# Normalizing the last group's keys and queries separately, and another order of three products in an eight-core transformer kernel

### Which function is being tuned?

```python
def _L1_ffn_ref(x, gate_w, gate_b, w1, b1, w2, b2):
    ...
    def body(acc, p):
        w1e, b1e, w2e, b2e, ce = p
        h = jax.nn.relu(xf @ w1e + b1e)
        y = h @ w2e + b2e
        return (acc + y * ce[:, None], None)
    ...
def _l2norm(x):
    return x * jax.lax.rsqrt(jnp.sum(x * x, -1, keepdims=True) + EPS)
def _forward(x, ...):
    h = _rmsnorm(_layernorm(x, ln1_g, ln1_b), rms_in_w)
    q = _causal_conv_silu(h @ Wq, conv_q_w).reshape(b, t, H, Kd)
    k = _causal_conv_silu(h @ Wk, conv_k_w).reshape(b, t, H, Kd)
    v = _causal_conv_silu(h @ Wv, conv_v_w).reshape(b, t, H, Vd)
    q = _l2norm(q) * Kd ** (-0.5)
    k = _l2norm(k)
    g = -jnp.exp(A_log) * jax.nn.softplus(h @ Wa + dt_bias)
    beta = jax.nn.sigmoid(h @ Wb)
    o = _gated_delta_rule(q, k, v, g, beta)
    ...
```

### What was edited?

OWN's keys and queries are squared, summed, rooted and multiplied one after the other, each as 16 columns, and no longer as one set of 32. TensorE turns OWN's keys between the two halves of the convolution of Q, and its queries between the halves of the convolution of V. ScalarE squares the keys between the silus of Q and V. VectorE sums the keys' squares between the series' terms (15, 13, 11) and (9, 7, 5, 3), the queries' after the series, and multiplies both ahead of `vector_last`. In `down` of the top-2 mixtures the product with `hl` comes last of the three.

```diff
--- before.py
+++ after.py
@@ -66,12 +66,13 @@
         self.eng.wait_ge(self.sem, self.mark(ins))
 
 
-def three_products(pe_nc, out, left, right, start=True, stop=True, skip=False):
+def three_products(pe_nc, out, left, right, start=True, stop=True, skip=False, low_last=False):
 
 
 
     (lh, ll), (rh, rl) = left, right
-    for n, (a, b) in enumerate(((lh, rh), (lh, rl), (ll, rh))):
+    order = ((lh, rh), (ll, rh), (lh, rl)) if low_last else ((lh, rh), (lh, rl), (ll, rh))
+    for n, (a, b) in enumerate(order):
         ins = pe_nc.tensor.matmul(out, a, b, start=(start and n == 0), stop=(stop and n == 2),
                                   skip_group_check=skip)
     return ins
@@ -1074,7 +1075,8 @@
                         pe.wait_ge(y_used, n - 1)
                     cols = slice(c * D, (c + 1) * D)
                     ins = three_products(nc, psum[:, YB[n % 2], :], (w2h[e % DEPTH][:, cols], w2l[e % DEPTH][:, cols]),
-                                         (hh[:, n % 2, c, :], hl[:, n % 2, c, :]), start=(c == 0), stop=(c == FC - 1))
+                                         (hh[:, n % 2, c, :], hl[:, n % 2, c, :]), start=(c == 0), stop=(c == FC - 1),
+                                         low_last=True)
                     if c == FC - 1:
                         ins.then_inc(y_ready, 1)
 
@@ -1397,9 +1399,15 @@
 
             return psum[:, TB if g else first.bank, :]
 
-        def normed(g):
-
-            return slice(0, 32) if g == OWN else slice(16, 32)
+        NORMS = [(g, K) for g in range(GROUPS)] + [(OWN, Q)]
+
+        def norm_at(g, c):
+
+            return NORMS.index((g, c)) + 1
+
+        def columns_of(c):
+
+            return slice(16, 32) if c == K else slice(0, 16)
 
         decays = Decays(sb, sem, nc, psum, M, TB)
 
@@ -1447,23 +1455,20 @@
                     v.tensor_scalar(parts(g)[:, :, 0:CONV - 1], parts(g - 1)[:, :, GW:GW + CONV - 1].bitcast(F32),
                                     M.keep[:, g:g + 1], None, ALU.mult).then_inc(halo_ready, 1)
 
-                def sums(g):
-
-                    dve.wait_ge(sq2_ready, g + 1)
-                    v.tensor_reduce(ss2[:, normed(g)], sq2[:].rearrange("p a (n k) -> p (a n) k", k=KD)[:, normed(g)], AX.X, ALU.add)\
+                def sums(g, c=K):
+
+                    dve.wait_ge(sq2_ready, norm_at(g, c))
+                    v.tensor_reduce(ss2[:, columns_of(c)], sq2[:, int(c == K), :].rearrange("p (n k) -> p n k", k=KD), AX.X, ALU.add)\
                         .then_inc(ss2_ready, 1)
 
-                def norm(g):
-
-                    dve.wait_ge(rq_ready, g * 3 + 3)
-                    for n, dst, first_tile in ((0, M.q, OWN_FROM), (1, M.k, 0)):
-                        if n == 0 and g != OWN:
-                            continue
-                        ins = v.tensor_tensor(
-                            dst[:, g * GT - first_tile:(g + 1) * GT - first_tile, :].rearrange("p t (h k) -> p (t h) k", k=KD),
-                            psum[:, KB if n else QB, :].rearrange("p (n k) -> p n k", k=KD),
-                            rq[:, n * 16:(n + 1) * 16].unsqueeze(2).to_broadcast([P, 16, KD]), ALU.mult)
-                    ins.then_inc(k_used, 1)
+                def norm(g, c=K):
+
+                    dve.wait_ge(rq_ready, norm_at(g, c) * 3)
+                    dst, tile, bank = (M.k, g * GT, KB) if c == K else (M.q, g * GT - OWN_FROM, QB)
+                    v.tensor_tensor(
+                        dst[:, tile:tile + GT, :].rearrange("p t (h k) -> p (t h) k", k=KD),
+                        psum[:, bank, :].rearrange("p (n k) -> p n k", k=KD),
+                        rq[:, columns_of(c)].unsqueeze(2).to_broadcast([P, 16, KD]), ALU.mult).then_inc(k_used, 1)
 
                 def all_ab():
 
@@ -1494,12 +1499,14 @@
                 norm(2)
                 decays.vector_series(dve, chain)
                 decays.vector_terms(chain, (15, 13, 11))
+                sums(OWN)
                 decays.vector_terms(chain, (9, 7, 5, 3))
                 decays.vector_terms(chain, (1,))
                 decays.vector_second(dve, chain)
-                sums(OWN)
+                sums(OWN, Q)
+                norm(OWN)
+                norm(OWN, Q)
                 decays.vector_last(dve, chain)
-                norm(OWN)
 
             @block.gpsimd
             def _(pool):
@@ -1519,15 +1526,16 @@
                     link(g_.tensor_scalar(ms[:, part], ss[:, part], 1.0 / D, RMS_EPS, ALU.mult, ALU.add))
                     g_.tensor_tensor(r3[:, part], ms[:, part], power[:, part], ALU.pow).then_inc(r3_ready, 1)
 
-                def deviations(g):
-
-                    pool.wait_ge(ss2_ready, g + 1)
-                    if g:
-
-                        pool.wait_ge(k_used, g)
-                    which = normed(g)
-                    inverse_root(nc, pool, rq_ready, g * 3, rqt[:, which], ss2[:, which], rq[:, which], 1.0, RMS_EPS, nh32[:, which])
-                    pool.wait_ge(rq_ready, g * 3 + 2)
+                def deviations(g, c=K):
+
+                    n = norm_at(g, c)
+                    pool.wait_ge(ss2_ready, n)
+                    if 1 < n <= GROUPS:
+
+                        pool.wait_ge(k_used, n - 1)
+                    which = columns_of(c)
+                    inverse_root(nc, pool, rq_ready, (n - 1) * 3, rqt[:, which], ss2[:, which], rq[:, which], 1.0, RMS_EPS, nh32[:, which])
+                    pool.wait_ge(rq_ready, n * 3 - 1)
                     g_.tensor_tensor(rq[:, which], rqt[:, which], fac[:, which], ALU.mult).then_inc(rq_ready, 1)
 
                 link(g_.memset(nh32[:], -0.5))
@@ -1543,6 +1551,7 @@
                 second_norm(3)
                 deviations(2)
                 deviations(OWN)
+                deviations(OWN, Q)
 
             @block.scalar
             def _(act):
@@ -1598,15 +1607,13 @@
                         a_.activation(M.gate[:, 2 * n:2 * n + 2, :], psum[:, GATE[n], :].rearrange("p (t v) -> p t v", v=VAL),
                                       ACT.Silu).then_inc(gate_done, 1)
 
-                def squares(g):
-
-                    act.wait_ge(keys_turned, g + 1)
-                    if g:
+                def squares(g, c=K):
+
+                    act.wait_ge(keys_turned, norm_at(g, c))
+                    if c == K and g:
 
                         act.wait_ge(ss2_ready, g)
-                    if g == OWN:
-                        a_.activation(sq2[:, 0, :], psum[:, QB, :], ACT.Square)
-                    a_.activation(sq2[:, 1, :], psum[:, KB, :], ACT.Square).then_inc(sq2_ready, 1)
+                    a_.activation(sq2[:, int(c == K), :], psum[:, KB if c == K else QB, :], ACT.Square).then_inc(sq2_ready, 1)
 
                 def values(g):
 
@@ -1649,8 +1656,9 @@
                 values(2)
                 silu(OWN, K)
                 silu(OWN, Q)
+                squares(OWN)
                 silu(OWN, V)
-                squares(OWN)
+                squares(OWN, Q)
                 silu(OWN, V + 1)
                 decays.scalar_last(act)
                 values(OWN)
@@ -1718,16 +1726,15 @@
                                                    hT[:, g % 2, t * P:(t + 1) * P], M.wg[:], start=True, stop=True)
                         ins.then_inc(gate_ready, 1)
 
-                def turn_keys(g):
-
-                    pe.wait_ge(s2_ready, job(g, Q if g == OWN else K) + 1)
-                    if g:
+                def turn_keys(g, c=K):
+
+                    pe.wait_ge(s2_ready, job(g, c) + 1)
+                    if c == K and g:
 
                         pe.wait_ge(k_used, g)
-                    for c, bank in ((K, KB), (Q, QB))[:2 if g == OWN else 1]:
-                        for t in range(GT):
-                            tok = slice(t * P, (t + 1) * P)
-                            ins = nc.tensor.transpose(psum[:, bank, tok], th[:, c, tok], ident[:])
+                    for t in range(GT):
+                        tok = slice(t * P, (t + 1) * P)
+                        ins = nc.tensor.transpose(psum[:, KB if c == K else QB, tok], th[:, c, tok], ident[:])
                     ins.then_inc(keys_turned, 1)
 
                 def turn_values(g):
@@ -1770,9 +1777,11 @@
                 turn_values(2)
                 gate(OWN)
                 both(OWN, K)
-                both(OWN, Q)
+                convolve(OWN, Q, 0)
+                turn_keys(OWN)
+                convolve(OWN, Q, 1)
                 convolve(OWN, V, 0)
-                turn_keys(OWN)
+                turn_keys(OWN, Q)
                 convolve(OWN, V, 1)
                 pe.wait_ge(gate_done, 2)
                 decays.tensor_sums(pe)
```

### What did one profiled run look like?

The page is one execution under the profiler, slowest core; times in us unless marked ns, Lnnn a source line. Parts: engine busy times, 40 slices in busy tenths (PEclk is TensorE's granted clock), DMA queues, the critical chain, the costliest instruction groups (busy, mean ns, idle before and its releaser), DMA issues. The chain is left out here.

```text
span 736.2 us, 14694 instructions; the slowest of 8 cores (731.8 to 736.2 us)
## 1 busy us (share of the span) xinstructions
PE 601.7 (82%) x5633; PEld 490.1 (67%) x5633; DVE 522.7 (71%) x1239; ACT 454.5 (62%) x1069; POOL 190.8 (26%) x238
## 2 busy tenths in 40 slices
PE   0795779999986959999999999979966647566896
PEld 0674669989875648777777778767743636445675
DVE  3678857877756787788888787854359992356795
ACT  1264566767632555888878888745557951334894
POOL 0357400000003473134124110246241010023640
PEclk9997989999995885999999999989978565976999
DMA  4080000000000100311001110000000001050111
GB/s 102 18 255 20 1 0 2 0 1 2 0 2 4 58 1 0 119 58 57 32 26 58 58 57 1 1 1 1 0 2 4 5 3 33 4 181 22 45 43 44
DMA packets 22134, 24.30 MB, mean 33 GB/s; under 512 B 3432, under 2 KB 17584, under 8 KB 21040
## 3 DMA queue, kind: packets, MB, share of 16 engines
q1 hardware_dynamic: 19520, 22.53, 9.6%
q10 hardware_dynamic: 2544, 0.83, 0.5%
HBM read 23.01 MB, written 0.34 MB: 32 GB/s over the span
## 5 line engine op out<-in xcount | busy, mean ns | idle before, releaser
L911 DVE TENSOR_TENSOR ffn_hl<-ffn_hf,ffn_hh 128x512 fp32r<-128x512 f32 x160 | 132.4, 865 | 40.8 <-ACT ffn_hh L1028 39.7
L1022 ACT ACTIVATE ffn_hf<-psum,b1T 128x512 f32<-128x512 f32 x160 | 109.0, 688 | 32.8 <-PE psum L75 30.4
L1028 ACT ACTIVATE ffn_hh<-ffn_hf 128x512 fp32r<-128x512 f32 x160 | 95.6, 623 | 0.0
L75 PE MATMUL psum<-ffn_xh,ffn_w1h 128*128 128x512 f32 x152 | 63.1, 415 | 4.6 <-DVE ffn_hl L911 4.5
L75 PE MATMUL psum<-ffn_xh,ffn_w1l 128*128 128x512 f32 x160 | 64.7, 404 | 0.0
L604 DVE TENSOR_TENSOR attn_pTl<-psum,attn_pTh 128x512 fp32r<-128x512 f32 x64 | 42.4, 684 | 30.2 <-ACT attn_pTh L695 30.2
L75 PE MATMUL psum<-ffn_hh,ffn_w2l 128*128 128x512 f32 x160 | 63.1, 394 | 0.0
L75 PE MATMUL psum<-ffn_hh,ffn_w2h 128*128 128x512 f32 x152 | 61.0, 401 | 1.2 <-DVE ffn_hl L911 1.2
L75 PE MATMUL psum<-ffn_xl,ffn_w1h 128*128 128x512 f32 x152 | 60.8, 400 | 0.0
L75 PE MATMUL psum<-ffn_hl,ffn_w2h 128*128 128x512 f32 x152 | 59.5, 391 | 0.0
L695 ACT ACTIVATE attn_pTh<-psum 128x512 fp32r<-128x512 f32 x64 | 36.8, 599 | 30.1 <-PE psum L761 29.6
(11 more groups left out here) (467 smaller groups left out, 1581.2 us busy)
## 6 DMA issues: line engine op xcount, KB each, us to landing
ffn_coef_rows<-coef_scratch SPq DMA_DIRECT2D x8, 1024.0 KB, 4.8
gd_expert_w<-in_L_ffn_w_dram SPq DMA_DIRECT2D x9, 256.0 KB, 7.2
expert_w<-in_L_ffn_w_dram SPq DMA_DIRECT2D x2, 1024.0 KB, 7.9
expert_w<-in_L_ffn_w_dram SPq DMA_DIRECT2D x8, 256.0 KB, 7.2
ffn_coef_rows<-coef_scratch SPq DMA_DIRECT2D x8, 256.0 KB, 3.1
X<-in_x_dram SPq DMA_DIRECT2D x4, 256.0 KB, 6.9
gd_expert_w<-in_L_ffn_w_dram SPq DMA_DIRECT2D x1, 1024.0 KB, 9.4
gd_expert_w<-in_L_ffn_w_dram SPq DMA_DIRECT2D x1, 768.0 KB, 5.9
```

The source lines that it names most:

```text
L75: ins = pe_nc.tensor.matmul(out, a, b, start=(start and n == 0), stop=(stop and n == 2), skip_group_check=skip)
L911: nc.vector.tensor_tensor(hl[:, n % 2, c, :], hf[:, c, :], hh[:, n % 2, c, :].bitcast(F32), ALU.subtract)\
L1022: nc.scalar.activation(hf[:, c, :], psum[:, HB[c], :], ACT.Relu, bias=W.b1T[:, e * FC + c:e * FC + c + 1]).then_inc(hf_ready, 1)
L1028: nc.scalar.activation(hh[:, n % 2, c, :], hf[:, c, :], ACT.Copy).then_inc(hh_ready, 1)
```

### How fast was the old version?

| | us |
|---|---|
| median of 3 runs (lowest to highest) | 741.28 (740.59 to 742.65) |
| time of the profiled execution | 737.95 |
| its span (slowest core; all cores 731.8 to 736.2) | 736.2 |
| PE busy | 601.7 (82%), 5633 matmuls |
| PEld busy | 490.1 (67%), 5633 weight loads |
| DVE busy | 522.7 (71%) |
| ACT busy | 454.5 (62%) |
| POOL busy | 190.8 (26%) |

### What did the forecast say?

The prediction took the last engine of the delta inputs' block, VectorE, as the bound: 548.3 against 546.74 us, plus 1.6, mixtures 0, clock either way. It forecast 742.8 us, range 740.6 to 745.4.

### What happened to the run time?

New time over old: 1.005, so close to no change.

The changed kernel takes 745.25 us, the median of 13 runs (743.48 to 750.02), against 741.83 us for 13 runs of the kernel before. The ratio is 1.005, with a 95% interval of 1.0032 to 1.0069: slower by about 3.7 us (the medians themselves differ by 3.4). The profiled execution's slowest core spans 742.5 us against 736.2. On the chip of the experiments further down, many cores held a clock of 0.81 through long stretches, under the kernel before as well (752.97 to 783.09 us in 17 runs), so that those times come with wide intervals or none.

What follows compares the result with a forecast made beforehand.

Steps and rivals of the forecast that it cites:

- The mixtures: Top-2 mixtures: the new product order moves nothing, as the wait for hl precedes all three products; 0 us.
- The root in two parts: End of the delta inputs, GpSimd: splitting the 32-column inverse root brings keys and queries out by about 545.1, 1.6 us earlier.
- The delay of g: VectorE's softplus series: its next step waits for the keys' sum, so g's blocks come at 540.0, not 535.68; 4.3 us later.
- The block's end without the clock: End of the delta inputs: VectorE's last step ends at 548.3 against 546.74 before; plus 1.6 us.
- The clock: TensorE: less idling before the scan may return up to 1 us; a 2.6 us stop may slow the 3.2 us convolution as much.
- The gain in the scan: TensorE at the scan's start, formerly half clock after 6 us of idleness: idling less may give back up to 1 us.
- The rival: VectorE: the sum's wait is shorter or hidden, and earlier keys and queries decide; 739.7 us, no chance of its own given.

### Why the prediction named the right mechanism and the wrong size

**The main cause.** The kernel became slower by 3.7 us (ratio 1.005, 1.0032 to 1.0069) because VectorE, which executes its list in order, waits in the middle of the softplus series for the keys' squares. The stop of 3.46 us and the sum of 0.69 us delay g by 4.1 us; TensorE then stops for 2.7 us ahead of the last convolution, and its clock falls. The stage that makes the delta rule's inputs, from its first inverse root to the start of the scan, grows from 45.9 to 49.0 us. With this one sum put behind the series, and everything else as changed, the stage took 45.4 us, less than before; with nothing but a wait of 3.74 us put into the series of the old kernel it took 49.4 to 49.5 us. The loss goes with this stop and comes with it.

The Trainium skill, "TensorE: Matmul & The Clock Gate", section "Architectural detail: the array is 16× 32×32, not 1× 128×128", calls VectorE's queue "strict FIFO". The trace agrees: the next term of the series needed nothing of the squares and still began only behind the sum: the sum at 537.33 us, the term at 537.93.

**The mixtures, forecast at 0: right.** The wait for hl, the low part of the hidden layer, stands ahead of all three products in either order. The first mixture took 183.6 us before and after, and 183.7 with the new order alone.

**The root in two parts, keys and queries both out 1.6 us earlier: right, and without effect.** The last of the two came out 1.9 us earlier in the stage. They no longer set the end of the block; the decays did.

**The delay of g, forecast at 4.3 us: right.** It was 4.1. The sum of turn, half a convolution, silu, square and sum of squares, read from the durations of before, gave the order of events and their distances.

**The block's end without the clock, forecast at plus 1.6 us: near enough.** On core 4 of the changed kernel, whose clock stayed at 1.00 through the last convolution, the stage took 47.7 us, 1.8 more than before; with the stop filled by throwaway matmuls it took 47.3, 1.4 more. About 0.3 us of either is no delay of the block's last engine but a longer step from it to the scan (1.14 us and not 0.86), for which the prediction had no term; no run explains it.

**The clock, named as a risk either way and put into the sum at 0: here the prediction failed.** It said that the stop of 2.6 us might slow the last convolution (3.2 us) by up to as much again, set this against up to 1 us gained in the scan, and forecast a total of plus 1.5 us, which is the delay alone. But the stop fell ahead of 12 matmuls that were on the path. On seven of eight cores the clock was at 0.50 for much of them; the convolution took 4.7 us and not 3.2, and the stage 49.0 and not 47.7. With the stop filled, the same work took 3.2 us. So the clock cost 1.3 to 1.7 us in the stage, as much as the delay itself. The gain in the scan didn't come: the scan took 137.4 us against 136.4. Its clock was at 1.00 when VectorE began it at 552.79 us, but averaged 0.77 from 552 to 554 and 0.50 from 554 to 556; that puts the fall near 553.1, ahead of the scan's first matmul at 553.53. With the 1.5 us that the convolution was measured to lose, the sum would have been 3.1 us, or 744.4 us, beyond the bound of 0.3%; the forecast was 742.8 us and most likely within the bound.

The Trainium skill's page "TensorE: Matmul & The Clock Gate", section "What's actually happening", says that "the default state is throttled, and activity releases the throttle". The filled stop agrees with it: in its first execution, matmuls whose results nobody reads kept the clock at 1.00 through the last convolution on all eight cores.

**The rival, that the sum's wait is hidden and the time falls to 739.7 us: wrong.** The wait was 3.46 us, wholly in sight. The rival describes the kernel with the sum behind the series, whose stage did come out shorter than before, though by 0.5 us and not by 1.6: there VectorE waited 2.88 us for the queries' root, with the decays' last steps behind it.

**What stays open.** Why the clock fell on seven cores and not on the eighth, after stops of the same length, no run shows. The scan's 1.0 us more lies within what cores of one kernel differ by (134.8 to 138.5 us before). With the stop filled the scan took 134.9 us (132.0 to 137.4), and 134.8 to 135.3 on full-clock cores of another execution, which may have to do with where the clock falls; that was not isolated. What either repair, the sum moved or the stop filled, does to the whole time was not measured sharply enough to say. Stage and scan together are 4.1 us longer in the traces, the timed runs say 3.7.

### What carries over to other kernels?

Before a wait is put into an engine's list, look up what stands behind it in that list and who waits for it: here an early sum of 0.7 us, which freed a result nobody needed early, held up the longest chain of the stage. The same sum behind the chain kept the shorter roots, and its stage was 0.5 us shorter than before. And when a delay opens a stop of TensorE ahead of matmuls on the path, add the price of the clock to the sum as a term of its own: price those matmuls at the half-clock rate that the same trace shows elsewhere, and don't cancel it against a gain hoped for later.

### What did the runs show of the hardware?

- The clock fell behind the idle stretch, not in it. In the changed kernel TensorE was idle from about 539.3 to 542.0 us at a granted clock of 1.00; the 0.50 came while it was busy again, and its matmuls of 128x512 then took 0.63 us each, one every 0.43 us, against 0.40 and 0.23 at 1.00.
- Equal stops did not fare equally. A stop of 2.69 us on core 4 left the clock at 1.00; one of 2.70 us on core 3 of the same execution brought it to 0.50.
- Keeping TensorE busy with 12 throwaway matmuls (2.9 us) shortened the stage by 1.7 us, from 49.0 to 47.3.
- An inverse root on GpSimd took 2.90 us for 16 columns and 5.43 for 32: it goes almost by the column.
